# The expert stage of a mixture-of-experts kernel: its loops over pairs of tiles written out, and the expert numbers of the second products read earlier

**Profiler page.** The page is one execution under the profiler, slowest core; times in us unless marked ns, Lnnn a source line. Parts: engine busy times, 40 slices in busy tenths (PEclk is TensorE's granted clock), DMA queues, the critical chain, the costliest instruction groups (busy, mean ns, idle before and its releaser), DMA issues. The chain is left out here.

```text
span 2004.6 us, 38506 instructions
## 1 busy us (share of the span) xinstructions
PE 1705.2 (85%) x12188; PEld 1153.7 (58%) x12189; DVE 1255.3 (63%) x3301; ACT 893.3 (45%) x2332; POOL 418.8 (21%) x323
## 2 busy tenths in 40 slices
PE   4998897669999999999999999754308999999993
PEld 3776786533444444444443434344307999999993
DVE  4577336958888888787979798165633444444440
ACT  0344112124776767676767677532203333333331
POOL 2000211230101010101010000256551433333332
PEclk7999998867999999999999999955558999999996
DMA  3000871050413223232322221054412333333334
GB/s 106 13 0 0 249 240 34 0 107 12 84 25 77 32 61 49 60 49 60 49 60 46 39 54 21 20 164 148 131 64 48 54 52 51 54 55 50 53 48 110
DMA packets 137599, 131.89 MB, mean 66 GB/s; under 512 B 33478, under 2 KB 133778, under 8 KB 137371
## 3 DMA queue, kind: packets, MB, share of 16 engines
q1 hardware_dynamic: 112202, 102.81, 22.1%
q0 software_dynamic: 19968, 20.57, 6.3%
q10 hardware_dynamic: 5328, 7.24, 1.2%
HBM read 89.60 MB, written 45.24 MB: 67 GB/s over the span
## 5 line engine op out<-in xcount | busy, mean ns | idle before, releaser
L1301 DVE TENSOR_REDUCE half_max<-ps 128x1 f32<-128x384 f32 x1152 | 574.7, 548 | 88.1 <-PE ps L1034 79.7
L1216 ACT ACTIVATE short_then_w<-ps 128x384 f32<-128x384 f32 x768 | 333.4, 494 | 156.4 <-PE ps L1043 155.1
L1034 PE MATMUL ps<-short_then_w 96*128 96x384 bf16 x1152 | 387.0, 338 | 13.0 <-DMA short_then_w<-qk_parts 7.3
L1043 PE MATMUL ps<-short_then_w 99*128 99x384 bf16 x1152 | 375.4, 330 | 3.3 <-ACT short_then_w L1216 2.3
L1894 ACT ACTIVATE hiddenT<-ps,x_proj_then_x 128x128 f32<-128x128 f32 x624 | 167.0, 400 | 293.9 <-PE ps L1857 293.9
L1043 PEld LDWEIGHTS ps<-short_then_w 99*128 99x128 bf16 x1152 | 111.2, 97 | 250.1 <-ACT short_then_w L1216 91.3
L1822 POOL DMA_INDIRECT total<-slot_out,slot_out_at x104 | 169.9, 1634 | 323.0 <-DMA total<-slot_out,slot_out_at 268.7
L1871 PE MATMUL ps<-gate_then_w,hiddenT 128*128 x1248 | 216.5, 330 | 0.0
L1871 PEld LDWEIGHTS ps<-gate_then_w,hiddenT 128*128 128x128 f32 x1248 | 201.4, 190 | 6.2
L1216 ACT ACTIVATE gate_then_w<-ps 128x384 f32<-128x384 f32 x384 | 166.9, 493 | 49.5 <-PE ps L1043 48.3
L1034 PEld LDWEIGHTS ps<-short_then_w 96*128 96x128 bf16 x1152 | 113.2, 98 | 107.8 <-DVE half_max L1301 41.3
(11 more groups left out here) (219 smaller groups left out, 2406.7 us busy)
## 6 DMA issues: line engine op xcount, KB each, us to landing
short_then_w<-qk_parts SPq DMA_DIRECT2D x282, 96.0 KB, 3.8
toeplitz<-filt_rows SPq DMA_DIRECT2D x48, 512.0 KB, 5.4
qk_parts<-gate_then_w SPq DMA_DIRECT2D x24, 576.0 KB, 3.0
slot_rows<-slot_x SPq DMA_DIRECT2D x104, 96.0 KB, 1.9
total<-h_resid SPq DMA_DIRECT2D x8, 576.0 KB, 7.5
gate_then_w<-in_w SPq DMA_DIRECT2D x8, 576.0 KB
slot_rows<-slot_x SPq DMA_DIRECT2D x104, 33.0 KB, 1.9
h_resid<-in_txt ACTq DMA_DIRECT2D x8, 384.0 KB, 9.5
```

Source lines behind the costliest of these rows:

```text
L1034: nc.tensor.matmul(ps[:, k % SB, 0:QH], QS[0:SPLIT, g * GH + h, i * P:(i + 1) * P], KS[0:SPLIT, g * GH + h, half * QH:(half + 1) * QH], st ...
L1043: nc.tensor.matmul(ps[:, SB + c % XB, 0:QH], KS[:, g * GH + h, j * P:(j + 1) * P], QS[:, g * GH + h, half * QH:(half + 1) * QH], start=Tru ...
L1216: nc.scalar.activation(PT[M % 3][:, h, :], ps[:, SB + c % XB, 0:QH], ACT.Exp, scale=HD ** -0.5).then_inc(exp_set, 1)
L1301: nc.vector.tensor_reduce(mx[:, g, k // 2, k % 2:k % 2 + 1], ps[:, k % SB, 0:QH], AX.X, ALU.max).then_inc(mx_set, 1)
```

**Old kernel.**

| | us |
|---|---|
| median of 3 runs | 2007.58 |
| profiled execution, its own time | 2006.85 |
| its span in the trace | 2004.6 |
| first product of the expert stage, start (L1851) | 1513.85 |
| first and last add, start (L1822) | 1529.44, 1983.81 |
| TensorE busy in 1550 to 1950 | 400.00 |
| VectorE, ScalarE, GpSimd busy in 1700 to 1750 | 21.05, 19.25, 18.66 |

**Reference program.**

```python
h2 = _ln(x, ln2_g, ln2_b).reshape(B * S, D)          # 6144 tokens of 192
logits = h2 @ gate_w + gate_b
wts, sel = jax.lax.top_k(logits, TOPK)               # 2 of 8 experts
wts = jax.nn.softmax(wts.astype(jnp.float32), axis=-1).astype(x.dtype)
cw = (jax.nn.one_hot(sel, E, dtype=x.dtype) * wts[..., None]).sum(axis=1)
res = jnp.zeros_like(h2)
for e in range(E):
    he = jax.nn.gelu(h2 @ w1[e] + b1[e], approximate=False)   # 192 to 768
    res = res + cw[:, e:e + 1] * (he @ w2[e] + b2[e])         # 768 to 192
return x + res.reshape(B, S, D)
```

**Modification.** All engines run the 54 steps as straight code with constant numbers where a loop counter stood. TensorE reads both expert numbers of a second product at the head of the step, before the turning of rows and the first products. Every wait and buffer stays.

```diff
         def steps(engine, step):
 
-            for u in range(UP):
-                step(u, u, 0)
-            with engine.Fori(1, PAIRS // UP) as i:
-                for u in range(UP):
-                    step(None, u, i)
-            for u in range(2):
-                step(PAIRS + u, u, PAIRS // UP)
+            for j in range(PAIRS + 2):
+                step(j, j % UP, j // UP)
...
-                with sp.Fori(1, NSLOT // U) as i:
+                for i in range(1, NSLOT // U):
...
-                    if not (isinstance(i, int) and u == 0):
+                    if i > 0 or u > 0:
                         pool.wait_ge(y_out, i * 64 + u * 16)
...
-                for u in range(4):
-                    add_rows(0, u)
-                with pool.Fori(1, NSLOT // 4) as i:
+                for i in range(NSLOT // 4):
                     for u in range(4):
                         add_rows(i, u)
...
-                def output(i, u, first):
+                def output(i, u, first, experts):
                     v = u % 2
                     for t in range(2):
-                        s = tile(i, u, 2, t)
-                        e = expert_of(pe, s)
+                        s, e = tile(i, u, 2, t), experts[t]
                         pe.wait_ge(he_set, s + 1)
...
                 def step(j, u, i):
+                    if has(j, 2):
+                        experts = [expert_of(pe, tile(i, u, 2, t)) for t in range(2)]
                     if has(j, 0):
                         turn_rows(i, u)
                     if has(j, 1):
                         hidden(i, u, not has(j, 2))
                     if has(j, 2):
-                        output(i, u, not has(j, 3))
+                        output(i, u, not has(j, 3), experts)
```

**Outcome.** About level: a run takes 0.35% more time than it did.

The kernel became slower: the median is 2014.43 us (6 runs, 2012.6 to 2018.97) against 2007.58 us before, a ratio of 1.0035 with a 95% interval of 1.0022 to 1.0048. The profiled execution has a span of 2013.2 us against 2004.6.

The account below looks back on a forecast made before the run. The prediction took GpSimd's chain of adds, not TensorE, to bound the end of the expert stage. From 2007.6 us it took off 1 us for adds waiting for rows, giving 2006.6 us, range 2001 to 2012 us.

Parts of the forecast that it names:

- what bounds the stage: Expert stage: GpSimd's chain of adds ends it, 103 steps of 4.41 us each; TensorE is not on the path.
- the straight code of the adds themselves: GpSimd's adds: register arithmetic and the loop's branch cost nothing, as they run beside the start of the transfer.
- The change makes neither shorter: Each add's step: neither its own transfer (3.46 us) nor the 0.77 us until the next add starts gets shorter.
- the slower rival: Fetching written-out code disturbs the adds' transfers: a quarter of 104 land 0.6 us later, 2022 us; slower by over 0.2%: 0.20.
- the idle time of TensorE as the cost of the late reads: TensorE ahead of the second products: the change removes 5.6 us of idle time in 400 us, some 6 us in all.
- the 1 us that the sum took off: Mid-stage, five or six adds waited for new rows; a faster TensorE gives back about 1 us there.

**Why the prediction was wrong.**

**The main cause.** TensorE's straight code has to be fetched while it runs. In the expert stage that is a packet of 16.4 KB about every 13 us, 30 between 1575 and 1950 us where the loop before had none. The fetches move on the DMA engines at the same time as the adds to the result in HBM, which form the chain that sets the end. A fetch that begins 1.3 to 3.3 us after an add's start holds back part of that add: nine such steps took 5.30 us, where steps without a fetch took 4.39 both before and after, and these nine hold 8.1 us. Less the 1.9 us that four fetches cost before, and with about 2 us for the other fetches, large and small, this is the chain's 8.15 us but for rounding. With TensorE put back into its loop and all other engines written out, the kernel took 2007.32 us, a ratio of 0.9994 (0.9984 to 1.0004); with TensorE alone written out it took 2021.23 us, 1.0057 (1.0039 to 1.0075).

**Right: what bounds the stage.** It was said that the chain of adds sets the end and TensorE has slack. In both profiles each tile's rows were ready before the add ahead of them had landed. The change's 8.15 us on the chain and 0.40 us ahead of it are all of the 8.6 us by which the span grew.

**Right: the straight code of the adds themselves gains next to nothing.** Steps without a fetch are 4.394 us before and 4.392 after, and from landing to next start the 103 steps add up to 80.0 us before and 79.3 after. So the loop's branch and register arithmetic cost the chain some 0.7 us in the whole stage.

**Wrong: "The change makes neither shorter", taken as "leaves both alone".** This is the step that failed. The sum left the adds' transfer at its old length, and the transfer is what grew: from start to landing the 103 steps add up to 374.3 us before and 383.2 after. The first adds were straight code already and stood 4.64 and 4.26 us apart, and that was carried over to the whole stage. But the adds' own code was not the question, TensorE's was, and the same stretch held the warning: in the trace before, the step that ends at 1553.18 us took 6.04 us, and a large fetch fell 3.2 us into it, while TensorE's code for the loop was being fetched for the first time.

**Mis-sized: the slower rival.** It was named, as 2022 us, with a quarter of the 104 adds landing 0.6 us later, and given a chance of 0.20. In the profile it is nine adds with 0.9 us each and small change beside them. The number of fetches follows from the code's size and could have been had from the rows: in the trace before, TensorE's four packets at the head of the stage (1524 to 1563 us, until its loop was in) came 13 us apart, so the 390 us of looping after them would hold 30 once written out. The range ended at 2012 us for want of that count.

**Wrong: the idle time of TensorE as the cost of the late reads.** It was said that the change removes 5.6 us of idle time ahead of the second products. After it there are 5.6 us, and with the early reads alone 5.6 us and a ratio of 0.9999 (0.9989 to 1.0008). The idle time has another cause.

**Wrong: the 1 us that the sum took off.** A few adds were read as waiting for new rows, one of them after 3.8 us of idle time, and a faster TensorE was to give back about 1 us there. In the trace before, that add starts at 1796.10 us, and its rows had been ready for 4.96 us; no add waited for rows. From the landing of the one before to its start it took 1.54 us before and 1.52 after, where most steps take 0.77. What holds it up is not known, and nothing was given back.

**Beside the Trainium skill.** The Trainium skill, page "Runtime: NRT & Kernel Launch", section "Instruction fetch mechanics", says that the sequencer streams code in blocks of 16 KiB through a DMA queue of its own, that this is mostly hidden, and that kernels prefer full unrolling where possible. The trace agrees for the size on TensorE's queue (16.4 KB a packet; the other engines' are 8.2 KB) and for TensorE itself, whose busy time (400.00 us of 1550 to 1950) and idle time ahead of the second products (5.6 us) did not move. It differs for the kernel: the cost is hidden from the engine that fetches and falls on another engine's transfers, and the unrolled form is 0.35% slower here, so the measurement decides.

**What was shown and what was not.** Shown: TensorE's straight code causes the loss, and the loss sits in the adds' transfers, for the most part in the steps with a fetch at one moment of the add. Nearly shown: that the fetch and some rows of the add queue on the same DMA engine. The six pauses of more than 0.2 us in the add's packets, one before and five after, each end within 0.03 us of a fetch's end, with at most nine of 144 packets behind it; but the trace does not name a packet's engine. With a plain load of 16 KB in each pair and no code added to TensorE, two steps have the same pause, and the chain is 4.3 us longer in the one profile. Its time (1.0026, 1.0015 to 1.0036) proves less than it seems, as some 3 us of that loss come ahead of the first add, where ScalarE's table load for the gelu had become late. The same load spread over 16 rows gave 1.0016 (1.0006 to 1.0025), with 2.9 us lost ahead of the first add and a chain only 0.6 us longer; it fits, and on one profile it does not settle the matter. Why TensorE alone written out lost somewhat more than the whole change also stays open; 13 fetches, not nine, met an add at the bad moment in its profile.

**What to carry to other kernels.**

Before writing out a loop, count the code that will have to be fetched while it runs, and ask which transfer on the critical chain shares the DMA engines with it; the engine that fetches may show nothing. Where a chain of short transfers with a wait for each sets the end, keep the busy engine's loop small enough that no instruction packet shows in its window. To find such a cost, sort the steps of the chain by what else moved in them: here the mean step grew by 2%, but it was nine steps with 20% each.

**What the runs showed of the hardware that was not expected.**

- A loop of four pairs on TensorE ran from 1575 to 1950 us without a single packet on its instruction queue; written out, it had one of 16.4 KB about every 13 us. The other engines' packets are 8.2 KB (0.19 MB / 23, after).
- A fetch occupies a DMA engine for some 1.2 us (0.6% of 16 engines in 375 us for 30 packets), a plain row of 16 KB for 0.8 us (0.6% for 44).
- One 16 KB packet at the wrong moment lengthened a step of the adds by up to 1.7 us (6.11 us against 4.39, in the step from 1599.06 us after the change), more than the 1.2 us for which it occupies an engine on average.
